# Expert weights issued behind the mask, and two units' rows of maxima issued ahead of the fourth entry's q and k

**Profile.** How to read it: one execution, slowest core, us unless ns; L and a number is a source line. 1 busy time by engine, 2 the same in 40 slices (tenths; PEclk the granted TensorE clock), 3 DMA queues, 4 the chain that set the end, 5 groups by cost and what they waited for, 6 DMA issues and landing times.

```text
span 218.2 us, 4479 instructions
## 1 busy us (share of the span) xinstructions
PE 195.3 (90%) x1730; PEld 121.3 (56%) x1730; DVE 139.5 (64%) x324; ACT 88.9 (41%) x161; POOL 83.6 (38%) x104
## 2 busy tenths in 40 slices
PE   8999997960099999899999969999999999999991
PEld 3478884530066767577677634755545556555560
DVE  2888887750037787977678248476666782676652
ACT  6691112300036655644556298234442342334430
POOL 5436444000176552533243743244334430444331
PEclk9999999996569999999999999999999999999999
DMA  5702779769600000000000000000000011000002
GB/s 166 227 0 97 109 173 178 114 150 244 269 1 6 4 2 5 4 2 4 5 4 1 3 0 0 3 0 2 0 5 0 0 48 50 3 0 0 0 3 96
DMA packets 8413, 10.77 MB, mean 49 GB/s; under 512 B 2157, under 2 KB 7341, under 8 KB 8264
## 3 DMA queue, kind: packets, MB, share of 16 engines
q1 hardware_dynamic: 7416, 10.31, 18.7%
q10 hardware_dynamic: 976, 0.17, 0.4%
HBM read 7.20 MB, written 3.15 MB: 47 GB/s over the span
## 4 chain that ended last, share of the span: by engine, by line
PE 36%; issue 24%; POOL 13%; DMA 12%; SPq 5%; DVE 4%; ACT 3%; POOLq 1%; DVEq 0%
POOL work L378 12%; DMA scratch<-work 8%; PE ps L843 7%; PE ps L915 6%; PE ps L853 5%; PE ps L871 4%; DMA qk<-top_c 4%; PE ps L830 3%; SPq L277 3%; PE ps L949 3%; PE ps L922 2%; PE ps L864 2%; ACT w L498 1%; PE ps L928 1%; PE ps L796 1%
## 5 line engine op out<-in xcount | busy, mean ns | idle before, releaser
L378 POOL TENSOR_TENSOR work<-work 128x512 f16<-128x512 f32 (+1 forms) x26 | 30.1, 1156 | 55.4 <-ACT work L483 55.4
L447 ACT ACTIVATE p_t<-ps 128x768 f32<-128x768 f32 x32 | 26.0, 812 | 40.6 <-PE ps L853 40.4
L949 PE MATMUL ps<-xh,w 128*128 128x512 f16 (+1 forms) x104 | 39.5, 380 | 0.0
L949 PE MATMUL ps<-xl,w 128*128 128x512 f16 (+1 forms) x104 | 39.4, 379 | 0.0
L492 ACT ACTIVATE work<-ps 128x512 f32<-128x512 f32 (+1 forms) x26 | 15.5, 595 | 48.0 <-PE ps L949 48.0
L349 POOL TENSOR_SCALAR_AFFINE_SELECT p_t<-p_t 128x512 f32<-128x512 f32 x32 | 20.6, 645 | 34.0 <-ACT p_t L447 33.9
L578 DVE TENSOR_REDUCE top<-ps 128x2 f32<-128x256 f32 x32 | 13.6, 424 | 28.7 <-PE ps L843 28.4
L843 PE MATMUL ps<-qk 32*128 32x128 f32 (+1 forms) x256 | 30.9, 361 | 0.0
L752 DVE SCALAR_TENSOR_TENSOR work<-work,ps 128x512 f32<-128x512 f32 (+1 forms) x26 | 17.8, 685 | 20.4 <-ACT work L492 20.4
L853 PE MATMUL ps<-qk 32*128 32x256 f32 (+1 forms) x256 | 30.8, 360 | 0.0
L988 PE MATMUL ps<-w,work 128*128 128x256 bf16 (+1 forms) x208 | 27.0, 273 | 0.4 <-POOL work L378 0.4
(11 more groups left out here) (130 smaller groups left out, 260.3 us busy)
## 6 DMA issues: line engine op xcount, KB each, us to landing
scratch<-work SPq DMA_DIRECT2D x8, 256.0 KB, 4.6
qk<-scratch SPq DMA_DIRECT2D x16, 128.0 KB, 4.3
w<-in_w SPq DMA_DIRECT2D x1, 1584.0 KB
out<-att SPq DMA_DIRECT2D x4, 256.0 KB, 2.4
w<-in_w SPq DMA_DIRECT2D x1, 832.0 KB
xin<-in_x SPq DMA_DIRECT2D x1, 768.0 KB, 5.6
w_qkvg<-in_wqkvg SPq DMA_DIRECT2D x1, 512.0 KB, 6.5
qk<-top_c SPq DMA_DIRECT2D x32, 2.0 KB
```

What stands on the lines that cost most here:

```text
L378: pool.tensor_tensor(hp[0:r, 1, v % 4, :], h32[0:r, v % 4, :], hp[0:r, 0, v % 4, :], ALU.subtract).then_inc(hl_done, 1)
L447: act.activation(p_t[:, u % RING, i:i + 2, 0:SPARE], ps[:, 4 + i:6 + i, 0:SPARE], ACT.Exp, scale=HD ** -0.5).then_inc(exp_done, 1)
L949: mm = pe.matmul(ps[0:r, k0 + n, :], w_13[:, n, k, j * P:j * P + r], part[:, k, t0:t0 + HALF], start=(k == 0 and m == 0), stop=(k == KT2 - ...
```

**Timings so far.**

| what | value |
|---|---|
| time, median of 3 runs | 220.93 us (219.96 to 221.66) |
| the profiled execution | 219.92 us, span 218.2 us, mean granted TensorE clock 0.968 |
| busy TensorE / VectorE / ScalarE / GpSimd | 195.3 / 139.5 / 88.9 / 83.6 us |
| chain that ended last | TensorE 36%, issue 24%, GpSimd 13%, DMA 12% |
| of the chain: `scratch<-work`, `qk<-top_c` | 8% and 4% of the span |
| `w_13`, `w_2`, `pick` | 1584, 832 and 83.5 KB, one issue each |
| `w_o`, `b_o`, `b_g`, `tie_s` | 256, 128, 4 and 4 KB, one issue each |
| `scratch<-work` stores | 8 of 256 KB, 4.6 us from issue to landing |
| `qk<-scratch` loads | 16 of 128 KB, 4.3 us from issue to landing |

**Task.**

```
xn = layernorm(x)                        # x: 4 entries of 256 tokens, 256 wide
q, k, v = xn @ Wq + bq, xn @ Wk + bk, xn @ Wv + bv    # 16 heads of 16
q, k = rope(q), rope(k)
attn = softmax(causal(q @ k.T / sqrt(16)))
a = (attn @ v) @ Wo + bo
s = sqrt(softplus(xn @ gate_w.T))        # 8 experts; the top 2 by s + gate_b
y = sum over experts of cw * (silu(xn @ w1.T) * (xn @ w3.T)) @ w2.T
z = the shared expert, the same form, without cw
out = x + a + y + z
```

**Patch.** The issues of `w_13`, `b_o`, `b_g`, `tie_s`, `w_o`, `w_2` and `pick` stand directly behind that of the mask. The stores of an entry (`away`), the loads of its strips (`strips`) and the two DMAs of a unit's maxima (`top_away`) become helpers; those of units 0 and 1 are issued before the strips of the last entry, behind its stores.

```diff
             sp.dma_start(mask[:, :], causal).then_inc(late_in, 16)
 
-            for b in range(BATCH):
+            sp.dma_start(w_13[:, :, :, :], w13).then_inc(experts_in, 16)
+            sp.dma_start(b_o[:, :], bo.partition_broadcast(P)).then_inc(late_in, 16)
+            sp.dma_start(b_g[:, :], gate_b.partition_broadcast(P)).then_inc(late_in, 16)
+            sp.dma_start(tie_s[:, :], tie.partition_broadcast(P)).then_inc(late_in, 16)
+            sp.dma_start(w_o[:, :, :], wo.rearrange("(k p) n -> p k n", p=P)).then_inc(late_in, 16)
+            sp.dma_start(w_2[:, :, :], w2).then_inc(experts_in, 16)
+            sp.dma_start(pick[:, :], rows_of).then_inc(experts_in, 16)
+
+            def away(b):
+
                 for e in range(2):
                     sp.wait_ge(roped, 2 * b + e + 1)
                     sp.dma_start(scratch[b].rearrange("m (e p) t -> p e m t", e=2)[:, e],
                                  turned[b % 2][:, :, e, :]).then_inc(turned_out[e], 16)
...
+            def strips(b):
+
                 for e in range(2):
                     sp.wait_ge(turned_out[e], 16 * (b + 1))
                 for i in range(GH):
                     sp.dma_start(qk[STRIP * i:STRIP * i + HD, :, b, :, :].rearrange("p m g t -> p m (g t)"),
                                  scratch[b].rearrange("m (d i g) t -> i d m (g t)", g=GROUPS, i=GH)[i]).then_inc(stack_in[b], 16)
-                if b == 0:
-                    sp.dma_start(b_o[:, :], bo.partition_broadcast(P)).then_inc(late_in, 16)
...
-                    sp.dma_start(w_o[:, :, :], wo.rearrange("(k p) n -> p k n", p=P)).then_inc(late_in, 16)
-            sp.dma_start(w_13[:, :, :, :], w13).then_inc(experts_in, 16)
-            sp.dma_start(w_2[:, :, :], w2).then_inc(experts_in, 16)
-            sp.dma_start(pick[:, :], rows_of).then_inc(experts_in, 16)
-            for u in range(UNITS_A):
+            def top_away(u):
+
                 b, g = divmod(u, GROUPS)
                 sp.wait_ge(topt_done, u + 1)
...
+            away(0)
...
+            for b in range(BATCH):
+                if b == BATCH - 1:
+                    top_away(0)
+                    top_away(1)
+                strips(b)
+                if b + 1 < BATCH:
+                    away(b + 1)
+            for u in range(2, UNITS_A):
+                top_away(u)
```

More of the change, by code:

```diff
@@ L278, in _ @@
                                  scratch[b].rearrange("m (d i g) t -> i d m (g t)", g=GROUPS, i=GH)[i]).then_inc(stack_in[b], 16)
-                if b == 0:
-                    sp.dma_start(b_o[:, :], bo.partition_broadcast(P)).then_inc(late_in, 16)
-                    sp.dma_start(b_g[:, :], gate_b.partition_broadcast(P)).then_inc(late_in, 16)
-                    sp.dma_start(tie_s[:, :], tie.partition_broadcast(P)).then_inc(late_in, 16)
-                    sp.dma_start(w_o[:, :, :], wo.rearrange("(k p) n -> p k n", p=P)).then_inc(late_in, 16)
-            sp.dma_start(w_13[:, :, :, :], w13).then_inc(experts_in, 16)
-            sp.dma_start(w_2[:, :, :], w2).then_inc(experts_in, 16)
-            sp.dma_start(pick[:, :], rows_of).then_inc(experts_in, 16)
-            for u in range(UNITS_A):
+            def top_away(u):
                 b, g = divmod(u, GROUPS)
@@ L292, in _ @@
                                  top_c[s * GH:(s + 1) * GH, u % TOPS, :]).then_inc(tops_in[u % TOPS], 16)
+            away(0)
+            sp.wait_ge(minus_set, 1)
+            sp.wait_ge(zeros_set, 2 * BATCH)
+            sp.dma_start(qk[HD:P:STRIP, 1, :, :, :].rearrange("p b g t -> p (b g) t"),
+                         minus[:, :].unsqueeze(1).to_broadcast([GH, BATCH * GROUPS, SEQ])).then_inc(minus_in, 16)
+            for b in range(BATCH):
[7 more added lines that the diff above has]
+                top_away(u)
             for n in range(TILES // 2):
```

**Effect.** Change in run time: -4.6%.

The changed kernel takes 211.81 us, median of 4 runs (209.44 to 212.75), beside 221.3 us for the kernel before in 4 runs (219.96 to 222.12, one run more than in the table above): a ratio of 0.954 with a 95% interval of 0.943 to 0.965. The ratio compares the faster runs alone, without the one of 212.75 us; the two medians by themselves give 0.957. The profiled executions are 219.92 us (span 218.2) before and 211.07 us (span 209.3) after. By the medians the change is faster by 9.5 us, where 12.3 were forecast.

The account below looks back on a forecast made before the run. The prediction took TensorE's 12.40 us idle between the attention stages, behind the weights in the queue, as the bound. Unit 2 was to start 12.5 us earlier; the sum was 220.9 − 12.3 = 208.6 us, range 206.5 to 212.

Parts of the forecast that it names:

- the queue: Ahead of unit 0: the tiny maxima transfer, issued behind `w_13` and `w_2` (2.4 MB), releases TensorE after 12.40 us idle.
- The weights in the hole: Early DMA: weights fill the empty third slice (10.9 to 16.4 us); some 2.95 MB in all ends near 22.5 us.
- cheaper than feared: First stores: landing up to 4 us later, strips still there by about 32 us, before 35.41; counted as nothing.
- Unit 0 at 47.5 to 48, behind the stores: Attention's second stage: unit 0's maxima go out behind the last entry's stores, land near 47.5; unit 0 starts at 47.5 to 48.
- Unit 1 without a wait: Attention's second stage: unit 1 was expected to follow unit 0 without a wait.
- Unit 2 near 54.5: Attention's second stage: unit 2's maxima, behind the last strips, land near 54.5 us and unit 2 starts there.
- The 12.5 us saved at unit 2: Unit 2's start moves from 67.03 us to near 54.5: 12.5 us saved.
- the sum: Whole kernel: 220.9 − 12.3 = 208.6 us.
- The rest runs as before: Everything after unit 2's start: claimed to run as in the kernel before.

**Why the prediction was right in its cause, and its saving 3 us too large.**

**The main cause of the gain is the weights' place in the queue.** Before, unit 0's tiny maxima lay in the queue behind the last strips of q and k and 2.4 MB of expert weights, and TensorE stood idle for 12.40 us; after, it goes from the last transpose of maxima to unit 0 at 47.03 us without a wait. With the weights moved and the maxima left behind the last strips, the wait was 5.44 us and the kernel took 213.76 us against 222.54 for the kernel before (ratio 0.960); with the maxima moved and the weights left, 220.70 (0.991). The second alone gives little because ScalarE waits for the weights ahead of its first softmax: TensorE then stood 11.68 us behind unit 0 instead of 12.40 ahead of it. The forecast named the queue only. ScalarE's wait for the same weights was there in the program and the forecast did not speak of it; that the whole change removed this wait as well was luck.

The Trainium skill, "DMA: Bandwidth & Descriptors", section "Queues, rings and completion order", says that on each DMA engine the descriptors of one queue are consumed in ring order. The traces agree: unit 2's maxima, 4 KB behind 512 KB of strips, were 4.6 us from issue to use (50.39 to 55.03), and with them ahead of the strips unit 2 started at 52.75 without a wait.

**The weights in the hole: right, and cheaper than feared in the trace after the change.** The forecast let the weights end near 22.5 us and the first stores land up to 4 us later, and counted nothing for it. The stores went out 0.8 us later and took as long as before (4.5 us to the strips). In that time the DMA engines moved 128 GB/s, beside 130 in the kernel before, so the weights were through by about 19.4 us; the second and third slices had moved 363 and 272 GB/s. The last stores even went out earlier than before (40.22 against 40.94 us), since the loads of `b_o`, `b_g`, `tie_s` and `w_o` no longer stand between the first strips and the second stores. The delay differs between executions: in the traces of the five kernels with the weights early, VectorE waited 1.14 to 3.82 us for its tiny biases `b_qk`, and in the one with 3.82 unit 0 started at 48.19 us in place of 47.03.

**Unit 0 at 47.5 to 48, behind the stores: it started at 47.03, straight behind TensorE's own transposes. Unit 1 without a wait: right (50.02). Unit 2 near 54.5: it started at 55.03.** The 12.5 us saved at unit 2 were 12.0; the sum took 12.3 and gave no reason for the 0.2 between. The new order itself held the last strips back: unit 1's maxima, now ahead of them in SyncE's program, waited for ScalarE's copy, and the strips went out 8.3 us behind their stores in place of 5.6. What that adds to unit 2's wait was not measured.

**"The rest runs as before": this step failed.** It cost 3.1 us of the profiled execution, all of it TensorE's clock. The forecast had read in the kernel before that TensorE is slow behind its gap (7.4 us from unit 0 to unit 2), and did not carry this over to the wait that it put ahead of unit 2.

- The forecast priced unit 2's new wait but not what follows it. After those 2.27 us of idle time unit 2 to unit 3 took 5.00 us at a granted clock of 0.66, where before it took 3.47 at 1.00. That is 1.5 us. With TensorE kept busy in the wait by matmuls that nobody reads, the same stretch took 3.49 us at 1.00, so the idle time was the cause. With the maxima of units 2 and 3 too ahead of the last strips, wait and slow stretch both went, and the kernel took 206.73 us.
- At the handover from attention to the experts TensorE waits 0.62 and 1.08 us, in the kernel before 0.63 and 1.08. There the clock stayed at 1.00 (4.83 us for the stretch behind); after the change it fell to a mean of 0.74 (6.47 us): 1.6 us. With such matmuls in those two waits as well as in the one ahead of unit 2, the clock stayed at full speed to the end, the stretch took 4.83 us again, and the time was 208.21 us, the runs within 0.9 us.

The Trainium skill, "TensorE: Matmul & The Clock Gate", Part 1, says that a gate passes half or all of the array's clock, by how busy the engine has lately been. The traces agree with two levels: at the handover the 512-column matmuls started 0.43 us apart while the clock was down (121.51, 121.94, 122.37 us) and 0.215 apart after.

What stays open is why the handover keeps its clock in the trace of the kernel before and loses it after the change, with the same waits in front. In the traces of the kernels that still had a long wait ahead of unit 0 (12.40 us before, 5.44 with the weights moved alone, 11.68 behind unit 0 with the maxima moved alone) it did not fall; in three without one it did, by 1.6, 3.1 and 3.2 us over 4.83. That is a pattern of a few executions, not a cause. The spans of the whole change, 207.7, 209.3, 210.8 and 211.0 us with mean clocks of 0.986, 0.976, 0.971 and 0.971, would fit falls of 0, 1.6 and, twice, 3 us; but only the 209.3 was traced, and the wait for `b_qk` differs between executions too. Filling the handover of the kernel before gave 0.999 (0.995 to 1.004), so no such cost was found there. More maxima ahead of the strips and a filled handover were not tried together.

That the median lay within the forecast range of 206.5 to 212 us owes something to luck as well: the two falls of the clock were not in the forecast, and two of the four runs took 212.54 and 212.75 us.

**What to carry to other kernels.**

A large load belongs into a hole of the DMA row early on, not in front of a tiny transfer that the bottleneck engine waits for; and before counting on it, look for every engine that waits for the same load, since moving the maxima alone only shifted the wait from unit 0 to unit 1. Small loads that an engine needs at that time should be through first: `b_qk` held VectorE for 1.14 to 3.82 us beside the weights. When a long wait is removed, look at which transfer is behind the next large one and move it too: two more units' maxima ahead of the strips brought a further 3.8 us to the start of unit 3. A wait of TensorE costs more than its length when the clock falls behind it (2.27 us of wait cost 3.8); matmuls that nobody reads keep the clock where the wait can't be removed.

**What the runs showed of the hardware that was not expected.**

- The granted clock fell after short waits of an engine that had been busy: after 2.27 us (mean 0.66 for 5.00 us), and at the handover after waits of 0.62 and 1.08 us with work between (mean 0.74 for 6.47 us, and 0.58 and 0.59 for 8.01 and 7.90 us in two other kernels). Waits of 0.63 and 1.08 us left it at 1.00 in the kernel before.
- The two slices in which the weights move show 244 and 269 GB/s in the kernel before, and 138 and 404 with the maxima alone moved. From the issue of `w_13` to the engine that waited for the last of the weights it was 10.9 and 10.7 us all the same (48.31 to 59.24, 50.56 to 61.29).
- Four loads of 0.5 KB that ScalarE issued at 3.1 to 6.3 us, the weights being issued by SyncE from 5.16, came late enough to hold VectorE for 1.27 us, and for 1.14 to 3.82 us in the traces of the five kernels with the weights early; without the weights there, VectorE did not wait for them. Their own issuing engine did not keep these small loads clear of the large ones.
